# Moving batch 1's values and AVs, holding back GpSimd's weight splits, and adding 18 zero matmuls in a gated cross-attention and expert layer

## The chip, the cores and the metric

One Trainium2 chip, all 8 of its cores, two dies of four cores (0 to 3, 4 to 7). Each core takes 2 of the 16 batches and a copy of every weight; the cores exchange nothing. The metric is device time in microseconds (us) of the slowest core, so a gain counts only as far as the slowest core shares it. TensorE's clock has two levels here, 1.2 and 2.4 GHz; the profile shows them as a granted clock of 0.5 and 1.0.

## The reference, cut to what matters

```python
def xattn(q, k, v, wq, wk, wv, wo):        # 16 heads of 16 columns, causal, 256 rows and keys
    scores = einsum('bhqd,bhkd->bhqk', q @ wq.T, k @ wk.T) / sqrt(16)
    attn = softmax(where(causal, scores, -inf))
    return einsum('bhqk,bhkd->bhqd', attn, v @ wv.T) @ wo.T
def ffn(h, wi, bi, wo, bo, lora_A, lora_B, gate_w, gate_b):
    scores = softmax(h @ gate_w.T + gate_b)            # 8 experts, the best two are taken
    for e in range(8):
        inter = h @ wi.T + bi + (h @ lora_A[e].T) @ lora_B[e].T
        out += count(top_i == e) * val_sum * (relu(inter) @ wo.T + bo)
x = x + tanh(g_xattn) * xattn(layernorm(x), ctx, ctx, ...)
x = x + tanh(g_ffn) * ffn(layernorm(x), ...)
```

x and ctx are 16 x 256 x 256, the hidden width is 1024, the LoRA rank 16, all float32.

## The kernel before, in words

**Data.** A core has 512 tokens, in 2 batches of 2 tiles of 128 rows. Each float32 operand of a matmul is kept as two parts: ScalarE copies it into a rounded part (`_hi`), and GpSimd (for weights) or VectorE (for activations) subtracts to get the rest (`_lo`). A product is then three matmuls, hi by hi, lo by hi and hi by lo (`products`, L426).

**The order of the work.** It is written out by hand in the table `STEPS`. Every engine walks the same table in its own loop and does its part of each step, so a step's place in the table sets its place in four queues at once. The PSUM banks are given out by `banks_of`: a step that fills a bank waits (`wait_free`) until the step that filled it before has been read out (`taken`, counted up by ScalarE or VectorE).

The steps that matter here, with the batch as their second number:

- `kh`, `k`, `q`: the keys' and queries' projections, on TensorE at L426. ScalarE then makes the rounded part, and VectorE the rest (keys: L887, `k_hi_lo`; queries: L890, `q_lo`).
- `v`: the values, 12 matmuls at L426; ScalarE copies them into `v_ones`. `v`, 1 uses bank 7 before.
- `xT`, `x2T`: transposes (L553) of the normalised rows `xn`. `xT`, 1 fills bank 7, which the second half of `k`, 1 held before, so it waits for VectorE's L887 as well as for the normalisation.
- `sc`, n, k: scores of a pair of heads. S is one matmul group whose row maxima VectorE takes (L878); ST is the same scores transposed, with the maxima worked in; ScalarE takes their exponentials (L691, into `early`), and GpSimd zeroes what the causal mask excludes (L1042). A step may have S, ST or both.
- `R`: transposes of 4 heads' maxima (L564), which ScalarE copies (`max_rows`, L714) and VectorE adds into `q_lo` (L899).
- `AV`, b, quad: the probabilities of 4 heads times the values (L579); `raw`: ScalarE's copy of it. `oT` (L590): transposes of that, divided by the sums on VectorE (`att`, L937); `nT` (L596): transposed again, with ScalarE's `c_hi` and VectorE's `c_lo` (L812); `wo`: the output projection (L426), which VectorE adds to x (L948).
- `ln2`: the second layer norm, a chain of small instructions on VectorE (L777 to L806) ending in `xn`, which `x2T` needs. `lg`: the router's logits (L426, 8 columns); `first`, `second`: the two best experts, on VectorE. `a`: LoRA's first product. `m1`, `m2`: transposes of the chosen experts (L626). `base`, `up1`, `up2`, `down`: the expert network (L426 and L446), for `base` with `wi`, for `up1` and `up2` with `wb`.
- `warm`: matmuls of a 128x512 bf16 tile of zeros (`keep_warm`, L420) whose result nobody reads. There are 24 of them at the start and 3 in one step ahead of `x2T`, 0.

**The first layer norm.** VectorE normalises batch 0 at the start and batch 1 in the middle of its queue: statistics (L777) ahead of `q`, 0, and the rest (L783 to L806) at `sc`, 0.

**GpSimd.** Beside the masks it makes every weight's `_lo` (L1019 and L1023) and, at each `k` step, the keys' small extra tiles (L1032). At `k`, 1 it first splits the weights WO and AB.

Of the kernel before, what the change touches and what calls it, by code (L numbers as in the profile page):

```python
# [28 lines left out]
NB = ALL_BATCH // CORES  # L29
T = SEQ // P  # L30
# [38 lines left out]

STEPS = [

# [1 line left out]

# [6 lines left out]
    ("first", 0), ("a", 0), ("second", 0), ("base", 0, 0), ("m1", 0), ("base", 0, 1), ("m2", 0),  # L82

    ("up1", 0, 0), ("oT", 1, 0), ("oT", 1, 1), ("up1", 0, 1), ("up2", 0, 0), ("nT", 1), ("base", 0, 2), ("up2", 0, 1), ("wo", 1),
    ("ln2", 1), ("up1", 0, 2), ("base", 0, 3), ("up1", 0, 3), ("up2", 0, 2), ("down", 0, 0), ("x2T", 1), ("up2", 0, 3), ("lg", 1),
# [13 lines left out]
def banks_of(fill):  # L99

    kind, b = fill[0], fill[1]
    if kind in ("S", "ST"):
        return ((0, 1), (2, 3), (4, 5))[fill[1] % 3 if kind == "S" or fill[1] < 12 else 1 + fill[1] % 2]
    if kind in ("k", "q"):
        return (({"k": 0, "q": 3}[kind] if b == 0 else 6) + fill[2],)
    if kind in ("base", "up1", "up2"):
        return (((1, 2, 3, 1), (7, 0, 2, 3))[b][fill[2]],)
    if kind == "oT":
        return (((7, 7), (5, 6))[b][fill[2]],)
    if kind == "result":  # L110
        return (DOWN_BANKS[b][fill[2]],)
    if kind == "R":
        return (7,)
    return ({"xT": (2, 7), "v": (5, 7), "AV": (6, 6), "nT": (7, 5), "wo": (7, 6), "x2T": (7, 5), "lg": (0, 6), "a": (7, 5),
             "m1": (0, 6), "m2": (7, 5)}[kind][b],)


# [16 lines left out]
def fill_of(step):  # L134

    return step if step[0] in ("S", "ST", "k", "q", "result") else fills_of(step)[0]
# [5 lines left out]
FILL_AT, _count, _last = {}, {}, {}  # L142
for _step in STEPS:
    if _step[0] in NO_FILL:
# [33 lines left out]
def flamingo_layer(nc, x, ctxT, g_xattn, g_ffn, wqT, wkT, wvT, woT, wiT, bi, w2T, bo, abT, bT, gate_b, out):  # L178
    with ExitStack() as ctx:
        def sb(name, shape, dt):  # L180
            return ctx.enter_context(nc.sbuf_tensor(name, shape, dt))

        def sem(name):
            return ctx.enter_context(nc.semaphore(name))

        def pair(name, n, cols):

            return sb(name + "_hi", [P, n, cols], F32R), sb(name + "_lo", [P, n, cols], F32R)

        psum = ctx.enter_context(nc.psum_tensor("psum", [P, 8, 512], F32))  # L190
        bank = [psum[:, i, :] for i in range(8)]


        wv, wo = (pair(n, DK, D) for n in ("wv", "wo"))
# [49 lines left out]
        raw = [cin[:].rearrange("p n (h t) -> p (n h) t", t=SEQ), late[:, 1024:2048].rearrange("p (q t) -> p q t", t=SEQ)]  # L244
# [9 lines left out]
        lg = sb("lg", [P, NB, T, EXPERTS], F32)  # L254
# [18 lines left out]
        xn_ready = sem("xn_ready")  # L273
# [12 lines left out]
        def nth(step):  # L286

            return FILL_AT[fill_of(step)][:2]

        def ps_of(step):  # L290
            return bank[nth(step)[0]]
# [10 lines left out]
        def wait_taken(eng, step):  # L302
            b, n = nth(step)
            eng.wait_ge(taken[b], n)

        def wait_free(eng, step):

            for held in sorted(FILL_AT[fill_of(step)][2]):
                wait_taken(eng, held)
# [104 lines left out]
        def _(pe):  # L414
            mm = nc.tensor.matmul

            def keep_warm(dst, n):

                for _ in range(n):
                    mm(dst[:], zeros[:, 0:P], zeros[:], start=True, stop=True)  # L420
# [109 lines left out]
            def step(s):  # L530
# [10 lines left out]
                    project(kind[0], b, {"kh": ((0, 0), (1, 0)), "k": ((0, 1),), "q": ((0, 0), (0, 1), (1, 0))}[kind])  # L541
                    return
                if kind == "warm":
                    wait_taken(pe, ("S", 15))
                    keep_warm(bank[0], 3)
                    return
                ps = ps_of(s)
                if kind == "xT" or kind == "x2T":
# [98 lines left out]
            pe.wait_ge(consts, 1)  # L647
            for s in STEPS:
                step(s)

        @block.scalar
        def _(act):
# [3 lines left out]
            def split_weight(n):  # L656
                load, dst, stage = weights[n]
                act.wait_ge(w_loaded[load], 16)
                if n in (WK, WQ):
                    copy(into_half(dst[0], 0), as_staged(stage))  # L660
                    copy(into_half(dst[0], 1), as_staged(stage)).then_inc(w_hi, 1)
                    return
                copy(dst[0][:] if n < FFN_PIECES[0] else dst[0], stage).then_inc(w_hi, 1)
# [91 lines left out]
            split_weight(WQ)  # L755
            for s in STEPS:
                if s == ("q", 0):
# [13 lines left out]
        def _(dve):  # L771
# [222 lines left out]
            context_lo(0)  # L994
            for s in STEPS:
                if s == ("q", 0):
# [13 lines left out]
        @block.gpsimd  # L1010
        def _(pool):
            p_ = nc.gpsimd

            def split_weight(n):
                _, dst, stage = weights[n]
                pool.wait_ge(w_hi, n + 1)
                if n in (WK, WQ):
                    for c in range(2):
                        last = p_.tensor_tensor(into_half(dst[1], c), as_staged(stage), into_half(dst[0], c), ALU.subtract)  # L1019
                    last.then_inc(w_lo, 1)  # L1020
                    return
                hi, lo = (part[:] if n < FFN_PIECES[0] else part for part in dst)
                p_.tensor_tensor(lo, stage, hi, ALU.subtract).then_inc(w_lo, 1)  # L1023

            def step(s):
                kind, b = s[0], s[1]
                if kind == "k":
                    for m in range(DK):
                        pool.wait_ge(k_hi_ready, DK * b + m + 1)
                        for i in range(GROUPS):  # L1030
                            at = GROUPS * m + i
                            last = p_.tensor_scalar(k2_one[QUADS * b + at], k2_signed[:, at, :], parity[:, 0:1], sixteenth[:], ALU.mult, ALU.add)  # L1032
                        last.then_inc(ones_ready, 1)
                elif kind == "sc":
                    k = s[2]
                    if k is not None:
                        _, j0 = heads_of(k)
                        wait_taken(pool, ("ST", k))
                        heads = probs[:, k // 2 % PSLOTS, j0 * 3 * P:(j0 + 2) * 3 * P].rearrange("p (j t) -> p j t", j=2)
                        for at in (0, SEQ):  # L1040
                            blk = heads[:, :, at:at + P]
                            p_.affine_select(out=blk, in_=blk, pattern=[[0, 2], [1, P]], compare_op=ALU.is_ge, fill=0.0,  # L1042
                                             base=0, channel_multiplier=-1).then_inc(masked, 1)
                elif kind == "up2" and PAIRS * b + s[2] != LAST_PAIR:
                    n = PAIRS * b + s[2]
                    pool.wait_ge(h_hi_ready, n + 1)
                    p_.tensor_tensor(h_lo[:, slots_of(n), :], hidden[:, n % HSLOTS], h_hi[:, slots_of(n), :], ALU.subtract).then_inc(h_ready, 1)  # L1047

            p_.memset(ident[:], 0.0)
            p_.memset(causal[:], 0.0).then_inc(pool_step, 1)  # L1050
            pool.wait_ge(pool_step, 1)
            p_.affine_select(out=ident[:], in_=ident[:], pattern=[[-1, P]], compare_op=ALU.not_equal, fill=1.0,
                             base=0, channel_multiplier=1)
            p_.affine_select(out=causal[:, 0, :], in_=causal[:, 0, :], pattern=[[-1, P]], compare_op=ALU.is_ge, fill=MASKED,
                             base=0, channel_multiplier=1).then_inc(pool_step, 1)
            pool.wait_ge(pool_step, 2)
            p_.tensor_copy(ident_b[:], ident[:]).then_inc(consts, 1)
            p_.memset(v_ones[:], 1.0).then_inc(consts, 1)
            split_weight(WK)
            split_weight(WQ)  # L1060
            pieces = iter(FFN_PIECES)
            for s in STEPS:
                if s == ("k", 0):
                    split_weight(WV)
                if s == ("k", 1):
                    split_weight(WO)
                    split_weight(AB)
                if s[0] == "sc" and s[1] is not None and 1 <= s[1] <= len(FFN_PIECES):
                    split_weight(next(pieces))
                step(s)  # L1070
# [40 lines left out]
```

## Time and profile before

| | |
|---|---|
| median of 2 runs | 131.52 us (131.46 to 131.57) |
| the profiled execution's own time | 129.85 us |
| its span, first to last instruction of the slowest core (core 3) | 127.2 us |
| the other cores' spans | 123.9 to 126.1 us |
| TensorE busy in the span | 111.8 us (88%) |
| VectorE, ScalarE, GpSimd busy | 79.4, 55.6, 51.7 us |
| DMA traffic | 5.69 MB, nearly all in the first 19 us |

A time in the rows below is counted from the span's start. "Idle before" in square brackets is how long the engine had stood still and what released it. A TensorE row's duration reaches to the end of its last matmul; matmuls overlap, so the next row may start before the one above has ended. One matmul of a stream comes 0.12 us after the one before it at the full clock, for 256 columns.

### The profile page before, as it was taken

To read this page: it belongs to the slowest core of one execution; us is meant where nothing else is said; L and a number is where in the kernel's file an instruction comes from. 1 tells how busy PE (TensorE), PEld (TensorE's weight loads), DVE (VectorE), ACT (ScalarE), POOL (GpSimd) and SP (SyncE) were. 2 spreads that over 40 slices of the span, in tenths; PEclk is the share of its full clock that TensorE was granted. 3 is DMA by queue.
4 is the path that set the end of the run, shared out by engine and by line. 5 is a ranking of instruction groups with operands and counts; after the bars stand their busy time and mean duration, and the time that the engine had idled before them with its cause. 6 is when DMAs were issued, how large, how long until landed. Compare 5 with 4: busy or idle time off the path is not lost.

```text
span 127.2 us, 2769 instructions; the slowest of 8 cores (123.9 to 127.2 us)
## 1 busy us (share of the span) xinstructions
PE 111.8 (88%) x1087; PEld 91.7 (72%) x1087; DVE 79.4 (62%) x216; ACT 55.6 (44%) x101; POOL 51.7 (41%) x74
## 2 busy tenths in 40 slices
PE   6996999289889799989969589999999979999991
PEld 2355998069676455556658249999999969999980
DVE  2850799962433787867625841845699898664462
ACT  4274872330516898757374321106536400365500
POOL 7069796942034999953440400000440610015500
PEclk9999999965877999999999965579999999999999
DMA  3989991100000000000000000000000000002002
GB/s 99 232 249 264 345 305 48 38 0 0 0 5 0 0 3 5 0 8 0 5 0 0 0 5 0 0 0 0 5 0 0 0 3 5 0 0 82 0 0 82
DMA packets 5228, 5.69 MB, mean 45 GB/s; under 512 B 864, under 2 KB 4832, under 8 KB 5216
## 3 DMA queue, kind: packets, MB, share of 16 engines
q1 hardware_dynamic: 5216, 5.52, 14.3%
q8 instruction: 8, 0.13, 0.4%
q14 instruction: 4, 0.03, 0.1%
HBM read 5.00 MB, written 0.52 MB: 43 GB/s over the span
## 4 chain that ended last, share of the span: by engine, by line
PE 64%; DVE 16%; ACT 8%; issue 3%; DMA 3%; POOL 3%; SPq 0%; ACTq 0%
PE psum L426 31%; PE psum L446 8%; PE psum L514 5%; PE psum L579 5%; PE psum L564 3%; PE psum L522 3%; DMA early<-in_wkT 3%; PE psum L527 3%; POOL wk_lo L1019 3%; PE psum L553 2%; DVE q_lo L890 2%; ACT early L691 2%; PE psum L590 2%; ACT wk_hi L654 2%; DVE xn L806 1%
## 5 line engine op out<-in xcount | busy, mean ns | idle before, releaser
L1047 POOL TENSOR_TENSOR h_lo<-late,h_hi 128x512 fp32r<-128x512 f32 x7 | 9.0, 1290 | 39.4 <-DVE h_hi L974 39.4
L749 ACT ACTIVATE late<-psum,bi_sb 128x256 f32<-128x256 f32 x32 | 12.9, 476 | 20.5 <-PE psum L426 20.4
L878 DVE TENSOR_REDUCE neg_max<-psum 128x2 f32<-128x256 f32 (+1 forms) x32 | 16.2, 550 | 7.5 <-PE psum L527 7.4
L1042 POOL TENSOR_SCALAR_AFFINE_SELECT early<-early 128x256 f32<-128x256 f32 x32 | 12.9, 428 | 10.9 <-ACT early L691 10.9
L691 ACT ACTIVATE early<-psum 128x768 f32<-128x768 f32 x16 | 13.0, 812 | 8.1 <-PE psum L514 7.8
L514 PE MATMUL psum<-q,k_hi_lo 32*128 32x256 f32 (+1 forms) x64 | 9.0, 296 | 2.1 <-ACT early L691 1.9
L522 PE MATMUL psum<-k_hi_lo,q 32*128 32x128 f32 (+1 forms) x64 | 10.5, 346 | 0.0
L970 DVE TENSOR_TENSOR late<-late 128x512 f32<-128x512 f32 x8 | 5.9, 741 | 7.2 <-ACT late L749 6.0
L514 PEld LDWEIGHTS psum<-q,k_hi_lo 32*128 32x128 f32 x64 | 6.4, 182 | 5.5 <-issue 5.3
L426 PE MATMUL psum<-xT_hi,wi_hi 128*128 128x256 f32 x32 | 10.1, 316 | 0.0
L426 PE MATMUL psum<-xT_lo,wi_hi 128*128 128x256 f32 x32 | 9.8, 305 | 0.0
L1023 POOL TENSOR_TENSOR wi_lo<-late,wi_hi 128x512 fp32r<-128x512 f32 x4 | 5.1, 1286 | 11.3 <-ACT wi_hi L654 11.3
L426 PE MATMUL psum<-xT_hi,wi_lo 128*128 128x256 f32 x32 | 9.7, 303 | 0.0
L420 PE MATMUL psum<-zeros 128*128 128x512 bf16 x27 | 8.3, 476 | 1.3 <-DVE zeros L980 1.3
L522 PE MATMUL psum<-k_hi_lo,q_lo 32*128 32x128 f32 (+1 forms) x64 | 9.4, 289 | 0.0
L446 PE MATMUL psum<-w_hi,h_hi 128*128 128x256 f32 x32 | 9.2, 289 | 0.1
L426 PE MATMUL psum<-a_hi,wb_hi 128*128 128x256 f32 x32 | 9.2, 289 | 0.0
L446 PE MATMUL psum<-w_lo,h_hi 128*128 128x256 f32 x32 | 9.0, 282 | 0.0
L446 PE MATMUL psum<-w_hi,h_lo 128*128 128x256 f32 x32 | 9.0, 281 | 0.0
L426 PE MATMUL psum<-a_hi,wb_lo 128*128 128x256 f32 x32 | 9.0, 281 | 0.0
L426 PE MATMUL psum<-a_lo,wb_hi 128*128 128x256 f32 x32 | 9.0, 280 | 0.0
L553 PE MATMUL psum<-ident,xn 128*128 128x128 f32 x16 | 3.2, 329 | 5.1 <-DVE k_hi_lo L887 2.9
(159 smaller groups left out, 314.2 us busy)
## 6 DMA issues: line engine op xcount, KB each, us to landing
late<-in_wiT SPq DMA_DIRECT2D x2, 512.0 KB, 8.8
late<-in_w2T SPq DMA_DIRECT2D x1, 1024.0 KB, 12.1
xin<-in_x SPq DMA_DIRECT2D x2, 256.0 KB, 5.1
cin<-in_ctxT SPq DMA_DIRECT2D x2, 256.0 KB, 6.5
late<-in_bT SPq DMA_DIRECT2D x1, 512.0 KB, 9.8
out<-late SPq DMA_DIRECT2D x4, 128.0 KB, 1.7
early<-in_wkT SPq DMA_DIRECT2D x1, 256.0 KB, 4.2
early<-in_wqT SPq DMA_DIRECT2D x1, 256.0 KB, 6.6
```

Of the source, the lines that this page charges most:

```text
L420: mm(dst[:], zeros[:, 0:P], zeros[:], start=True, stop=True)
L426: last = mm(dst, lhs[a](i), rhs[b](i), start=first, stop=True, skip_group_check=True)
L446: last = mm(dst, a[:, slot, t * P:(t + 1) * P], w2[w][:, c, :], start=(c == 0 and k == 0 and t < banks), stop=True, skip_group_check=True)
L514: last = mm(pair_of(("ST", k))[:, j, at], kk[rows, P * t:P * (t + 1)], q[rows, quad, P * t:SEQ], start=(stage == 0), stop=(stage == 3), sk ...
L522: mm(pair_of(("S", n))[:, j, at], q[rows, quad, P * t:P * (t + 1)], k2_hi_lo[rows, quad, 0:P * (t + 1)], start=(stage == 0), stop=False, s ...
L579: last = mm(ps[HSLOT * j:HSLOT * (j + 1), c0 + kt * P:c0 + SEQ], v_ones[:, v0:v0 + HSLOT], src, start=(kt == 0), stop=(kt == 1), skip_grou ...
L691: nc.scalar.activation(dst, pair_of(("ST", k)), ACT.Exp, scale=SCALE).then_inc(taken[nth(("ST", k))[0]], 1)
L749: last = nc.scalar.activation(dst[:, i, :], ps[:, i * SEQ:(i + 1) * SEQ], ACT.Relu, bias=bi_sb[:, c:c + 1])
L878: last = v.tensor_reduce(neg_max[:, quad, j0:j0 + 2, t], pair_of(fill)[:, :, P * t:P * (2 * t + 1)], AX.X, ALU.max, negate=True)
L970: v.tensor_tensor(hidden[:, n % HSLOTS], relu1[:, n % 2], relu2[:, n % 2], ALU.add).then_inc(hidden_ready, 1)
L1042: p_.affine_select(out=blk, in_=blk, pattern=[[0, 2], [1, P]], compare_op=ALU.is_ge, fill=0.0, base=0, channel_multiplier=-1).then_inc(mas ...
L1047: p_.tensor_tensor(h_lo[:, slots_of(n), :], hidden[:, n % HSLOTS], h_hi[:, slots_of(n), :], ALU.subtract).then_inc(h_ready, 1)
```

## The change

It edits the table of steps, one bank, the `warm` step and one wait:

- `v`, 1 goes from behind `R`, 0 to ahead of `xT`, 1, and from bank 7 to bank 4. Bank 4 is filled next by `sc`, 2.
- Batch 1's four AVs go later: `AV`, 1, 0 from ahead of `oT`, 0, 1 to ahead of `nT`, 0; `AV`, 1, 2 and its `raw` from ahead of `wo`, 0 to behind `sc`, None, 14; `AV`, 1, 1 from ahead of `sc`, None, 15 to behind it; and `AV`, 1, 3 from behind `x2T`, 0 to ahead of it. `oT`, 0, 1, `sc`, None, 12 and 13 change places around them.
- A `warm` step now names how many zero matmuls it has and the fill whose bank it may write once that is free. The one with 3 goes, and there are seven: 2 and 2 around `sc`, 4, and 3, 2, 4, 2, 3 between `R`, 7 and `lg`, 0, together 18.
- GpSimd waits ahead of splitting WO and AB until VectorE has written the last of batch 1's normalised rows.

```diff
-    ("sc", 0, None), ("k", 1), ("sc", 1, None), ("xT", 1), ("sc", 2, None), ("q", 1), ("sc", 3, None), ("R", 0), ("v", 1),
-    ("sc", 4, None), ("sc", 5, 0), ("R", 1), ("sc", 6, 1), ...
+    ("sc", 0, None), ("k", 1), ("sc", 1, None), ("v", 1), ("xT", 1), ("sc", 2, None), ("q", 1), ("sc", 3, None), ("R", 0),
+    ("warm", 1, 2, ("S", 4)), ("sc", 4, None), ("warm", 1, 2, ("S", 5)), ("sc", 5, 0), ("R", 1), ("sc", 6, 1), ...
...
-    return ({"xT": (2, 7), "v": (5, 7), ...
+    return ({"xT": (2, 7), "v": (5, 4), ...
...
                 if kind == "warm":
-                    wait_taken(pe, ("S", 15))
-                    keep_warm(bank[0], 3)
+                    wait_free(pe, s[3])
+                    keep_warm(ps_of(s[3]), s[2])
                     return
...
                 if s == ("k", 1):
+                    pool.wait_ge(xn_ready, NB * T)
                     split_weight(WO)
                     split_weight(AB)
```

In the changed kernel every line behind the table has a number 3 higher than before, and behind GpSimd's new wait 4 higher.

TensorE behind `sc`, 1, before: the transposes of batch 1 (`xT`, 1) follow the scores at once.

```order
L527 MATMUL psum<-causal,ident_b 128x2x128 x2
L553 MATMUL psum<-ident,xn 128x128 x4
L522 MATMUL psum<-k_hi_lo,q 128x128 x2
L522 MATMUL psum<-k_hi_lo,q_lo 128x128 x2
L522 MATMUL psum<-k_hi_lo,q 128x256 x2
L522 MATMUL psum<-k_hi_lo,q_lo 128x256 x2
```

The same place after the change, where the values' matmuls (`wv_hi`, `wv_lo` by the context's parts) stand between:

```order
L530 MATMUL psum<-causal,ident_b 128x2x128 x2
L429 MATMUL psum<-wv_hi,c_hi 128x256
L429 MATMUL psum<-wv_lo,c_hi 128x256
...
L429 MATMUL psum<-wv_hi,c_lo 128x256 x4
L556 MATMUL psum<-ident,xn 128x128 x4
L525 MATMUL psum<-k_hi_lo,q 128x128 x2
```

Twelve matmuls of 256 columns have come in ahead of the four transposes.

TensorE from `wo`, 0's end to the logits of batch 0, before (`q,k_hi_lo` and `q_lo,h_hi` are scores, `early,v_ones` an AV, `ab_hi,xT_hi` the logits):

```order
L426 MATMUL psum<-wo_hi,c_lo 128x256 x4
...
L579 MATMUL psum<-early,v_ones 32x256 x4
L579 MATMUL psum<-early,v_ones 32x128 x4
...
L420 MATMUL psum<-zeros 128x512 x3
L553 MATMUL psum<-ident,xn 128x128 x4
L579 MATMUL psum<-early,v_ones 32x256 x4
L579 MATMUL psum<-early,v_ones 32x128 x4
L426 MATMUL psum<-ab_hi,xT_hi 128x8
```

And after, from the last of `wo`, 0 on:

```order
L429 MATMUL psum<-wo_hi,c_lo 128x256 x4
...
L423 MATMUL psum<-zeros 128x512 x2
...
L582 MATMUL psum<-early,v_ones 32x256 x4
L582 MATMUL psum<-early,v_ones 32x128 x4
L423 MATMUL psum<-zeros 128x512 x4
L582 MATMUL psum<-early,v_ones 32x256 x4
L582 MATMUL psum<-early,v_ones 32x128 x4
L423 MATMUL psum<-zeros 128x512 x2
L556 MATMUL psum<-ident,xn 128x128 x4
L423 MATMUL psum<-zeros 128x512 x3
L429 MATMUL psum<-ab_hi,xT_hi 128x8
```

No AV stands between the transposes `x2T` and the logits any more; three of them stand ahead of the transposes, with zero matmuls around them.

GpSimd at `k`, 1 after the change, with its waits (before, the first row reads `[waits w_hi]`):

```order
L1026 TENSOR_TENSOR wo_lo<-early,wo_hi 128x512 [waits w_hi,xn_ready]
L1026 TENSOR_TENSOR ab_lo<-early,ab_hi 128x272 [waits w_hi]
L1035 TENSOR_SCALAR h_lo<-h_hi,parity,sixteenth 128x256 [waits k_hi_ready]
```

The order of GpSimd's own instructions is the same; the one new wait stands ahead of all that follow.

## Rows read from the trace of the kernel before

**Rows 1.** The page's slices, 3.18 us each: busy tenths of TensorE and GpSimd, TensorE's granted clock.

```profile
PE   6996999289889799989969589999999979999991
...
POOL 7069796942034999953440400000440610015500
PEclk9999999965877999999999965579999999999999
```

**Rows 2.** Core 3, TensorE in order of time: start, us, instruction [idle before].

```profile
14.57 1.09 PE L426 MATMUL psum<-xT_lo,wq_hi 128*128 128x256 f32 x8
...
22.57 0.39 PE L527 MATMUL psum<-causal,ident_b 128*128 128x256 bf16 x2
25.89 0.90 PE L553 MATMUL psum<-ident,xn 128*128 128x128 f32 x4 [2.92 <-DVE k_hi_lo L887]
...
30.09 1.91 PE L426 MATMUL psum<-xT_lo,wq_hi 128*128 128x256 f32 x8
...
34.86 0.64 PE L564 MATMUL psum<-ident,neg_max 128*32 128x128 f32 x16 [0.43 <-DVE q_lo L890]
...
41.18 0.64 PE L564 MATMUL psum<-ident,neg_max 128*32 128x128 f32 x16
```

**Rows 3.** Core 3, TensorE in order of time, from `oT`, 0, 0 to `up1`, 0, 0.

```profile
60.87 0.66 PE L590 MATMUL psum<-ident,cin 128*128 128x128 f32 x4
...
65.87 0.65 PE L564 MATMUL psum<-ident,neg_max 128*32 128x128 f32 x16 [0.81 <-DVE c_lo L812]
...
70.72 0.82 PE L420 MATMUL psum<-zeros 128*128 128x512 bf16 x3
73.74 0.99 PE L553 MATMUL psum<-ident,xn 128*128 128x128 f32 x4 [2.19 <-DVE xn L806]
...
76.11 0.38 PE L426 MATMUL psum<-ab_hi,xT_hi 128*128 128x8 f32 x1
...
85.16 0.36 PE L426 MATMUL psum<-a_hi,wb_hi 128*128 128x256 f32 x1
```

**Rows 4.** Core 3, the chain that ended last: the values of batch 1.

```profile
36.10 2.69 PE psum L426 x12
```

**Rows 5.** Span and mean granted clock of core 6.

```profile
core 6: 126.1 us, clock 0.932
```

**Rows 6.** Core 6, TensorE in order of time: `xT`, 1, then `R`, 1, `oT`, 0, 0 and `up1`, 0, 0.

```profile
27.19 0.66 PE L553 MATMUL psum<-ident,xn 128*128 128x128 f32 x4 [2.91 <-DVE k_hi_lo L887]
...
39.85 0.64 PE L564 MATMUL psum<-ident,neg_max 128*32 128x128 f32 x16
...
59.97 0.66 PE L590 MATMUL psum<-ident,cin 128*128 128x128 f32 x4
...
84.16 0.36 PE L426 MATMUL psum<-a_hi,wb_hi 128*128 128x256 f32 x1
```

**Rows 7.** Core 3, VectorE in order of time, batch 0's norm and then batch 1's.

```profile
4.46 0.17 DVE L786 TENSOR_SCALAR norm<-moments 128x2 f32<-128x2 f32 x1
...
19.19 1.15 DVE L786 TENSOR_SCALAR norm<-moments 128x2 f32<-128x2 f32 x1
20.37 0.69 DVE L787 TENSOR_SCALAR norm<-norm 128x2 int32<-128x2 int32 x1
...
22.46 1.12 DVE L806 SCALAR_TENSOR_TENSOR xn<-xin,moments,norm 128x256 f32<-128x256 f32 x2
...
24.44 1.39 DVE L887 SCALAR_TENSOR_TENSOR k_hi_lo<-psum,parity,h_hi 128x512 fp32r<-128x512 f32 x2
```

**Rows 8.** Core 3, GpSimd in order of time, the splits of WO and AB.

```profile
19.03 1.28 POOL L1023 TENSOR_TENSOR wo_lo<-early,wo_hi 128x512 fp32r<-128x512 f32 x1
20.27 0.76 POOL L1023 TENSOR_TENSOR ab_lo<-early,ab_hi 128x272 fp32r<-128x272 f32 x1
```

**Rows 9.** Core 3, VectorE in order of time: the rest of `nT`, 0, and `second`, 0.

```profile
65.13 0.69 DVE L812 TENSOR_TENSOR c_lo<-psum,c_hi 128x512 fp32r<-128x512 f32 x1 [1.38 <-ACT c_hi L654]
...
82.25 0.61 DVE L851 SCALAR_TENSOR_TENSOR diff<-key,tk,one 128x128 f32<-128x128 f32 x2
```

More of the change, by code:

```diff
@@ L74 @@
     ("kh", 0), ("xT", 0), ("k", 0), ("q", 0), ("v", 0), ("kh", 1),
[6 rows of a table removed]
-    ("first", 0), ("a", 0), ("second", 0), ("base", 0, 0), ("m1", 0), ("base", 0, 1), ("m2", 0),
[9 rows of a table added]
     ("up1", 0, 0), ("oT", 1, 0), ("oT", 1, 1), ("up1", 0, 1), ("up2", 0, 0), ("nT", 1), ("base", 0, 2), ("up2", 0, 1), ("wo", 1),
@@ L113, in banks_of @@
         return (7,)
-    return ({"xT": (2, 7), "v": (5, 7), "AV": (6, 6), "nT": (7, 5), "wo": (7, 6), "x2T": (7, 5), "lg": (0, 6), "a": (7, 5),
+    return ({"xT": (2, 7), "v": (5, 4), "AV": (6, 6), "nT": (7, 5), "wo": (7, 6), "x2T": (7, 5), "lg": (0, 6), "a": (7, 5),
              "m1": (0, 6), "m2": (7, 5)}[kind][b],)
```

13 rows, old and new, of the table STEPS are left out of this document.

## The prediction

> **What bounds the kernel now.** I read the slices first, then the cores, then TensorE, VectorE and GpSimd in order of time around each place where the slices show something. TensorE is busy in nine tenths of most slices, so it is the bound nearly everywhere. Its granted clock is full but for two stretches, slices 9 to 13 and 24 to 27, where it is 1.2 GHz instead of 2.4 for most of the time [rows 1]. Each stretch begins just after a slice in which TensorE did little: busy 2 tenths ahead of the first, 5 ahead of the second. So an idle TensorE costs twice here, once as a wait and again as matmuls at half speed. A stream of eight 256-column matmuls takes 1.09 us at the full clock and 1.91 us at half, though nothing else changed [rows 2].
>
> The first quiet place is a wait of 2.92 us ahead of `xT`, 1, let go by VectorE's keys [rows 2]. The second is a wait of 2.19 us ahead of `x2T`, 0, let go by the second layer norm [rows 3]. The slices of all 8 cores have both stretches; core 3 alone has a third dip, which spans the values of batch 1 [rows 1, 4]. The slowest core decides, so I follow core 3 (span 127.2 us in the table above), whose page this is, and core 6 (126.1 us), which reaches `xT`, 1 latest [rows 5, 6].
>
> **Place 1: the values into the wait, and GpSimd's splits later.** `sc`, 1 ends on TensorE at 22.57 + 0.39 = 22.96. Twelve 256-column matmuls come next; at the full clock they take 12/8 of 1.09 minus the overlap, 1.42 us, so TensorE is free at 24.4. Bank 4 is free by then, since query work on it ended well before.
>
> When does `xT`, 1 become ready? VectorE's L786 took 1.15 us for a 128x2 tile and L787 0.69, where the same L786 took 0.17 in batch 0 [rows 7]. Their ends, 20.34 and 21.06, fall with the ends of GpSimd's two splits, 20.31 and 21.03 [rows 8]. With those splits held back, L786 and L787 should take 0.17 each: 1.15 + 0.69 - 0.34 = 1.50 us off VectorE's queue. The normalised rows (1.12 us at 22.46) may also shorten, which I count at 0.2. So `xn` is ready at 23.58 - 1.7 = 21.9. VectorE still does one pair of maxima (the keys start 0.86 us behind the end of `xn`, 24.44 against 23.58) and the keys themselves (1.39) [rows 7], so `xT`, 1's bank is free at 24.2. TensorE is then still at the values; `xT`, 1 starts at 24.4, 1.5 us earlier than 25.89, and no idle slice is left.
>
> The Trainium skill ("SBUF — State Buffer", Who interferes with whom) says the port pair that VectorE and GpSimd share is an exclusive lock and that the loser waits for the whole instruction; it adds that a VectorE instruction with two SBUF inputs also contends with a GpSimd instruction that reads SBUF. The coinciding ends agree with the lock [rows 7, 8]. The second half speaks against the change: the held splits now run from 21.9 to 23.9 and push GpSimd's later work along, and an instruction with two SBUF inputs (L899, `q_lo`) could meet it.
>
> What runs beside the moved splits are the maxima and the keys. The keys took 1.39 us for two beside GpSimd's work [rows 7], and are no slower there than in batch 0, so between 0 and the +1.28 us of one whole split [rows 8] I take 0, which is where the row of the keys lies. Behind the new wait stand the keys' small tiles and the weight pieces; GpSimd is busy for only 13 of the 50 tenths of slices 9 to 13, 25 to 41 us [rows 1], which absorbs a delay of some 2 us.
>
> From `xT`, 1 on at the full clock: transposes 0.6; `sc`, 2 to 25.9 (it now waits for ScalarE's copy of the values, done near 25.0, no loss); `q`, 1 waits for VectorE's rest of `xT` until 26.3, then 3 x 0.95 = 2.85 us, to 29.1; `sc`, 3 beside VectorE's two `q_lo` (1.3 us, the second done at 30.6); `R`, 0 at 30.65 against 34.86. Then two zero matmuls (0.44), `sc`, 4 (0.8), two more (0.44), `sc`, 5 at 32.95 and `R`, 1 at 33.9. The four zero matmuls cost at most 0.9 us; half of it is hidden by the wait for `R`, 0's rows. The 2.69 us of values at half clock [rows 4] have left this place.
>
> So from `xT`, 1 to `R`, 1 it takes 9.5 us, where core 3 took 41.18 - 25.89 = 15.3 and core 6 39.85 - 27.19 = 12.7 [rows 2, 6]. **Gain: core 3 1.5 + 5.8 = 7.3 us; core 6 1.5 + 3.2 = 4.7 us.**
>
> **Place 2: from `oT`, 0, 0 (60.87) to `up1`, 0, 0 (85.16), 24.3 us** [rows 3]; core 6 has 84.16 - 59.97 = 24.2 [rows 6]. On core 3's times:
>
> `sc`, 12, `oT`, 0, 1 (held by VectorE until 62.3), `sc`, 13 and the AV fill to 64.35, where `nT` starts 0.55 us later than before, since it now stands behind the AV. Its rest is ready on VectorE at 66.35, where it was 65.82 [rows 9]. `R`, 7 is 0.5 us late, at 66.4, then three zeros (0.65), which cover the wait for ScalarE's maxima; `wo` starts at 67.55, and the layer norm is 0.45 us late, its first tile at 74.05.
>
> TensorE meanwhile has `sc`, 14, AV, 2 zeros, `sc`, 15, AV, 4 zeros, AV, 2 zeros: 0.6 + 0.8 + 0.44 + 0.6 + 0.8 + 0.87 + 0.8 + 0.44 = 5.35 us after `wo`'s end at 69.2. `x2T` starts at 74.55, 0.8 us later than before. A zero matmul is priced at 0.22 us from the three that took 0.82 to the last one's end [rows 3]. So the fillers cost here; the AV that stood behind `x2T` (1.44 us at half clock) is gone from there.
>
> `x2T` 0.6, three zeros 0.65, logits at 75.8 (before: 76.11). Then at the full clock 12 small matmuls 1.42, `a` 0.7, `base` 1.42, `m1` 0.2, `base` 1.42, which is 5.2 us instead of 8.9. `second` on VectorE ends near 81.0; before, it ended at 82.86 [rows 9], 4.0 us behind the logits' end. So VectorE is late next: `m1`'s products wait for it and `up1`, 0, 0 starts at 81.85, not 85.16. **Gain 3.3 us; the stretch is 21.0 us.** Behind it 42.0 us follow on core 3 (127.2 - 85.2) and on core 6 (126.1 - 84.2) alike, at full clock, untouched.
>
> **Sum.** Core 3: 127.2 - 7.3 - 3.3 = 116.6. Core 6: 59.97 - 4.7 + 21.0 + 42.0 = 118.3. Core 6 becomes the slowest, and the span falls by 127.2 - 118.3 = 8.9 us. The profiled execution took 129.85, so it gives 120.95; the median of the runs shown is 1.67 higher, 131.52, and less 8.9 gives **122.6 us**.
>
> **Rivals**, in the same measure.
>
> A. *The clock still dips late.* From 74.5 to 77 TensorE has transposes, zeros and 8-column matmuls, the thinnest place left. If the clock falls there, what follows runs at half for a few us: about 2 us of the 3.7 us won back by the clock. For it: core 3's third dip shows that one core may fall where seven do not [rows 1]. Against: zeros fill half of the place. 124.6 us.
>
> B. *The clock falls in the gap ahead of `R`, 7, and the fillers then turn against the kernel.* The wait there was 0.81 us [rows 3] and is now one of about 1.4, with no filler in it. At half clock `R`, 7, three zeros and `wo` take 2.2 us longer, then the 5.35 us of scores, AVs and zeros take about 10, and `x2T` comes at 81.5, not 74.55, followed by the old 11.4 us [rows 3]: 11 us back. On core 6 that is 118.3 + 11 = 129.3, or **133.6 us, slower than before**. It decides as soon as one core of eight falls at that place. Against: no clock fell between 60 and 66 before, with the same work in 5.0 us that is now spread over 5.5 [rows 1, 3].
>
> C. *Port relief is not what the rows suggest*, or the later GpSimd work blocks VectorE elsewhere. `xT`, 1 stays at 25.9 behind the values, with 1.5 us of idle. 124.1 us.
>
> D. *Zero matmuls do not hold the clock: the change does not do what it says.* The three ahead of `x2T` did not prevent a fall [rows 3]. Then place 2 is as slow as before plus the fillers at half clock, 5.3 us above the forecast. 127.9 us. Against: 24 zero matmuls start the kernel and the clock is full right behind them [rows 1].
>
> **How the numbers follow.** Forecast 0.60, A 0.13, C 0.09, D 0.09, B 0.09. A measurement of this kernel can tell about 2% from no change, 2.6 us, so faster is below 128.9. Faster: forecast, A, C and two thirds of D, 0.88. Same: the rest of D and two thirds of B, 0.09. Slower: 0.03. Low end: if no core has core 6's late start, the slowest would end at 117.2, and the zeros at place 1 may be free: 119.8. High end: D, 127.9; only B lies outside.
>
> **What would show it.** Right: granted clock full on all cores from 24 to 34 and through place 2; L786 in batch 1 at 0.17 us; `xT`, 1 with nearly no idle before it, near 24.4; `x2T` waited for by nothing; `m1`'s products late behind `second`. Wrong: any core at 0.5 between 60 and 85, L899 or the keys longer, or scores `sc`, 5 to 15 slower because GpSimd has fallen behind.

## The result, and the profile after

| | before | after |
|---|---|---|
| median of all runs shown | 132.23 us (10 runs, 128.51 to 134.59) | 120.6 us (11 runs, 120.23 to 121.29) |
| the profiled execution | 129.85 us | 120.94 us |
| its spans, slowest and fastest core | 127.2, 123.9 us | 119.2, 116.3 us |
| TensorE busy (slowest core) | 111.8 us | 107.3 us |

The time is 0.937 of before, 95% interval 0.932 to 0.941. That ratio leaves out executions of before in which one die ran slower than the other, which is why it is nearer to 1 than the two medians are.

The page of core 3, which was the slowest again. The slices are now 2.98 us each:

```profile
PE   5984999998898799989959999999999799999991
...
POOL 6029929099379999825520400002504400034400
PEclk9999599999999999999999999999999999999999
```

Both stretches of low clock [rows 1] are gone. What is left is one slice near 13 us, where TensorE waits for its first weights. In the same execution core 1 had its one low stretch elsewhere (its page):

```profile
PE   5989879989897889899689999999999799999991
...
PEclk9999999999999999999958999999999999999999
```

The cores of that execution, first to last instruction and mean granted clock:

```profile
core 0: 117.4 us, clock 1.000
core 1: 119.0 us, clock 0.986
core 2: 117.1 us, clock 1.000
core 3: 119.2 us, clock 0.986
core 4: 116.3 us, clock 1.000
```

Five of the six cores that never left the full clock need 116.8 to 117.4 us, and the sixth 116.3. The two that left it for 3.4 us need 119.0 and 119.2. So one low stretch costs a core about 1.8 us now, and by the mean clocks (0.983 or 0.986) every one of the changed kernel's executions had at least one such core, and none had one below 0.983.

VectorE on core 3, in order of time, over batch 1's first layer norm (for [rows 7]):

```profile
21.28 0.17 DVE L789 TENSOR_SCALAR norm<-moments 128x2 f32<-128x2 f32 x1
21.48 0.17 DVE L790 TENSOR_SCALAR norm<-norm 128x2 int32<-128x2 int32 x1
...
23.06 0.88 DVE L809 SCALAR_TENSOR_TENSOR xn<-xin,moments,norm 128x256 f32<-128x256 f32 x2
23.86 1.01 DVE L881 TENSOR_REDUCE neg_max<-psum 128x2 f32<-128x256 f32 x2
24.79 1.40 DVE L890 SCALAR_TENSOR_TENSOR k_hi_lo<-psum,parity,h_hi 128x512 fp32r<-128x512 f32 x2
...
34.25 0.49 DVE L902 SCALAR_TENSOR_TENSOR q_lo<-q_lo,parity,max_rows 128x256 fp32r<-128x256 f32 x1 [0.34 <-ACT max_rows L717]
```

1.15 and 0.69 us have become 0.17 and 0.17 on this core and five more. On cores 1 and 6 L789 took 0.30 us, and on core 1 L790 took 0.50, beside GpSimd's small key tiles. Beside the split of WO, which now runs from 24.02 to 25.31, the keys take 1.40 us, where they took 1.39 [rows 7].

TensorE on core 0, a core at full clock throughout, in order of time (for [rows 2, 3]):

```profile
22.75 0.39 PE L530 MATMUL psum<-causal,ident_b 128*128 128x256 bf16 x2
22.90 0.36 PE L429 MATMUL psum<-wv_hi,c_hi 128*128 128x256 f32 x1
...
24.40 0.60 PE L556 MATMUL psum<-ident,xn 128*128 128x128 f32 x4
...
28.45 1.09 PE L429 MATMUL psum<-xT_hi,wq_lo 128*128 128x256 f32 x8
...
31.10 0.64 PE L567 MATMUL psum<-ident,neg_max 128*32 128x128 f32 x16 [0.57 <-DVE q_lo L893]
...
34.61 0.64 PE L567 MATMUL psum<-ident,neg_max 128*32 128x128 f32 x16
...
54.16 0.66 PE L593 MATMUL psum<-ident,cin 128*128 128x128 f32 x4
...
59.68 0.64 PE L567 MATMUL psum<-ident,neg_max 128*32 128x128 f32 x16 [1.41 <-DVE c_lo L815]
...
68.10 0.60 PE L556 MATMUL psum<-ident,xn 128*128 128x128 f32 x4
...
75.40 0.35 PE L429 MATMUL psum<-a_hi,wb_hi 128*128 128x256 f32 x1 [0.26 <-DVE a_lo L967]
```

The transposes of batch 1 (24.40) and of `x2T` (68.10) have no wait before them any more, on any core. The wait ahead of `R`, 7 has grown from 0.81 [rows 3] to 1.41 us.

### The profile page after: what moved, and what is told of

Same layout as the page of the kernel before. It is cut to its first block, busy times and chain, and to the rows that moved or that the text cites. A ratio compares the mean times of both kernels' runs of the same rounds, so it can differ in the third digit from the quotient of the medians.

```text
span 119.2 us, 2800 instructions; the slowest of 8 cores (116.3 to 119.2 us)
## 1 busy us (share of the span) xinstructions
PE 107.3 (90%) x1102; PEld 86.3 (72%) x1102; DVE 76.6 (64%) x216; ACT 55.4 (46%) x101; POOL 51.0 (43%) x74
## 4 chain that ended last, share of the span: by engine, by line
PE 73%; DVE 9%; ACT 6%; DMA 4%; POOL 3%; issue 3%; SPq 0%; ACTq 0%
PE psum L429 33%; PE psum L449 9%; PE psum L517 6%; PE psum L582 5%; DMA early<-in_wkT 4%; PE psum L525 4%; PE psum L423 4%; PE psum L530 4%; PE psum L567 4%; POOL wk_lo L1022 3%; PE psum L556 2%; PE psum L593 2%; ACT wk_hi L657 2%; DVE key L833 2%; ACT early L694 1%
## 5 line engine op out<-in xcount | busy, mean ns | idle before, releaser
L423 PE MATMUL psum<-zeros 128*128 128x512 bf16 x42 | 12.3, 433 | 1.3 <-DVE zeros L983 1.3
L525 PE MATMUL psum<-k_hi_lo,q 32*128 32x128 f32 (+1 forms) x64 | 9.8, 325 | 0.3 <-issue 0.3
L429 PE MATMUL psum<-xT_hi,wi_hi 128*128 128x256 f32 x32 | 9.2, 288 | 0.0
L429 PE MATMUL psum<-xT_lo,wi_hi 128*128 128x256 f32 x32 | 9.0, 280 | 0.0
L429 PE MATMUL psum<-xT_hi,wi_lo 128*128 128x256 f32 x32 | 9.0, 280 | 0.0
L423 PEld LDWEIGHTS psum<-zeros 128*128 128x128 bf16 x42 | 4.1, 108 | 6.8 <-issue 3.5
L525 PE MATMUL psum<-k_hi_lo,q_lo 32*128 32x128 f32 (+1 forms) x64 | 8.9, 272 | 0.0
L815 DVE TENSOR_TENSOR xT_lo<-psum,xT_hi 128x512 fp32r<-128x512 f32 x4 | 2.8, 692 | 7.2 <-ACT xT_hi L657 7.1
## 6 DMA issues: line engine op xcount, KB each, us to landing
late<-in_bT SPq DMA_DIRECT2D x1, 512.0 KB, 10.2
```

The source lines that it names most:

```text
L429: last = mm(dst, lhs[a](i), rhs[b](i), start=first, stop=True, skip_group_check=True)
L525: mm(pair_of(("S", n))[:, j, at], q[rows, quad, P * t:P * (t + 1)], k2_hi_lo[rows, quad, 0:P * (t + 1)], start=(stage == 0), stop=False, s ...
```

## The experiments

Each kernel was timed against the kernel before; the ratio is to that. Where two changed kernels are compared, it is by their own times, since they vary less than the kernel before does. Kernels 1 to 4, 5 to 8 and 9 to 12 ran on three different chips, with the kernel before beside them but without the changed kernel, so a few tenths of a us between two of them can be the chip's. A low stretch that the text places in time is one of the profiled execution, seen in the granted clock.

The time of the slowest core mixes two things: how long a core takes at the full clock, and whether some core fell. To part them, the table takes every core of every execution: the mean span of those whose mean granted clock was 0.996 or more ("at full clock" below), and how many of all lay under 0.99, so that they fell somewhere.

| kernel | mean span at full clock | cores that fell, of all |
|---|---|---|
| the changed kernel | 117.0 us | 19 of 96 |
| 1, 2 | 118.7, 119.1 us | 14, 26 of 32 |
| 5, 6 | 117.8, 116.7 us | 19, 13 of 32 |
| 7, 8 | 117.3, 116.9 us | 0, 1 of 32 |
| 11, 12 | 118.2, 117.1 us | 1, 7 of 32 |

In kernels 3, 4 and 9 every core fell, in kernel 10 all but one.

**1. Without GpSimd's wait.**

```diff
-                    pool.wait_ge(xn_ready, NB * T)
```

> The changed kernel without GpSimd's new wait, so that WO and AB are split beside the first layer norm of batch 1 again. Theory (the two engines take turns at what they share, and VectorE's queue sets when batch 1's transposes can start): L789 and L790 are back at about 1.15 and 0.69 us on most cores, the transposes wait about 1.5 us behind the values, and the time is 121.6 to 122.4 us against 120.6. Rival (the wait does nothing, TensorE's values cover VectorE's delay, or the delayed GpSimd work costs as much later): 120.3 to 120.9 us.

Measured: 122.86 us (122.17 to 123.73), ratio 0.941 (0.925 to 0.958). That is 2.3 us above the changed kernel and a little above what the theory gave. Core 0, VectorE and TensorE in order of time:

```profile
20.77 1.15 DVE L789 TENSOR_SCALAR norm<-moments 128x2 f32<-128x2 f32 x1
21.95 0.69 DVE L790 TENSOR_SCALAR norm<-norm 128x2 int32<-128x2 int32 x1
```

```profile
27.46 0.66 PE L556 MATMUL psum<-ident,xn 128*128 128x128 f32 x4 [1.37 <-DVE k_hi_lo L890]
```

The durations are back, and with them a wait of 1.4 us. At full clock a core takes 1.7 us longer (118.7 against 117.0). The rest of the 2.3 us is the clock: 3 of 8 cores had a low stretch that began between 27 and 30 us, where no core of the changed kernel had one.

**2. The values back behind `R`, 0.**

```diff
-    ... ("sc", 1, None), ("v", 1), ("xT", 1), ...  ("sc", 3, None), ("R", 0),
+    ... ("sc", 1, None), ("xT", 1), ...  ("sc", 3, None), ("R", 0), ("v", 1),
-    "v": (5, 4)
+    "v": (5, 7)
```

> The changed kernel with batch 1's values back behind R, 0 and in bank 7, all else as changed. Theory (place 1 gains by filling an idle TensorE, and the clock there needs that work): TensorE idles about 1.2 us ahead of the transposes, the values take 1.4 us later plus up to 0.6 for their bank, and some cores fall to the lower clock there: 122.0 to 124.5 us. Rival (the earlier normalisation alone made the gain, and the values may stand anywhere): 120.3 to 121.2 us.

Measured: 124.59 us (123.65 to 125.14), ratio 0.960 (0.948 to 0.971), just above the theory's 122.0 to 124.5. The wait ahead of the transposes was 1.2 us on the slowest core (core 6; the views of waits):

```profile
PE psum L556 <- DVE k_hi_lo L890: 1.2, 1, 1.2
```

and 6 of 8 cores had a low stretch that began between 24.7 and 29 us. Where the values stand matters, in two parts of like size: the six cores that kept the full clock took 119.1 us, 2.1 more than in the changed kernel, and the other 1.9 us of the 4.0 are the clock.

**3. No zero matmuls at either place.**

```diff
                     wait_free(pe, s[3])
-                    keep_warm(ps_of(s[3]), s[2])
```

> The changed kernel with none of its 18 zero matmuls (the 24 at the start stay). Theory (the zeros hold the clock at place 2 and cost less than the fall): x2T starts about 0.8 us earlier, but the clock falls around it on most cores, and logits to base take 3 to 4 us longer: 122.5 to 125 us. Rival (moving the AVs is enough for the clock, the zeros only cost): 119.0 to 120.3 us and a full clock.

Measured: 127.36 us median of 5 (125.45 to 135.59), above the theory's 122.5 to 125 and without a ratio, so only the place of the loss is read from it, not its size. The profiled execution took 125.45 us. Its core 3 (the slices, 3.07 us each):

```profile
PEclk9999999999755599999976995599999999999999
```

All 8 cores had a low stretch that began near 70 us, five one near 60 as well (from 60 to 63 us), and two one of 10 us from 32. Where the zeros had been, TensorE now stood still: on core 0 for 0.80 us ahead of the last AV, whose mask GpSimd was still making, and for 0.78 us ahead of the logits. Moving the AVs is not enough; the zeros hold the clock at place 2 on every core, and at place 1 on two of eight.

**4. The kernel before with GpSimd's wait alone.**

```diff
                 if s == ("k", 1):
+                    pool.wait_ge(xn_ready, NB * T)
                     split_weight(WO)
```

> The kernel before with only GpSimd's new wait. Theory: L786 and L787 at 0.17 us, the idle time ahead of batch 1's transposes falls from 2.9 to about 1.2 us, worth 1.7 us, and 1 to 3 us more on cores whose clock then does not fall at place 1: 2 to 4 us under the kernel before. Rival (the wait is worth nothing by itself): within 0.7 us of the kernel before.

Measured: 126.9 us (126.34 to 127.13), ratio 0.976 (0.967 to 0.985): 2.4%, some 3.1 us. On core 3 the two instructions took 0.17 us each:

```profile
19.89 0.17 DVE L786 TENSOR_SCALAR norm<-moments 128x2 f32<-128x2 f32 x1
20.09 0.17 DVE L787 TENSOR_SCALAR norm<-norm 128x2 int32<-128x2 int32 x1
```

Only 2 of 8 cores fell near 26 us, where before all 8 did. One line that moves 2 us of another engine's work is worth more than the 1.7 us that it takes off the queue (by the interval, 1.9 to 4.3 us), because the shorter wait also saves the clock. Place 2 was lost on all cores, as before. Three cores fell near 12 us and four between 61 and 63 us, where in the profiled execution of before one and none did.

**5. The AVs back in their places, 14 zeros around them.**

```diff
-    ("R", 6), ("sc", None, 11), ("oT", 0, 0), ("sc", None, 12), ("oT", 0, 1), ("sc", None, 13), ("AV", 1, 0), ("nT", 0), ("R", 7),
-    ("warm", 0, 3, ...), ("wo", 0), ("ln2", 0), ("sc", None, 14), ("AV", 1, 2), ("raw", 1, 0), ("warm", 0, 2, ...), ("sc", None, 15),
-    ("AV", 1, 1), ("warm", 0, 4, ...), ("AV", 1, 3), ("raw", 1, 1), ("warm", 0, 2, ...), ("x2T", 0), ("warm", 0, 3, ...), ("lg", 0),
+    ("R", 6), ("sc", None, 11), ("oT", 0, 0), ("AV", 1, 0), ("oT", 0, 1), ("sc", None, 12), ("nT", 0), ("sc", None, 13), ("R", 7),
+    ("warm", 0, 3, ...), ("AV", 1, 2), ("raw", 1, 0), ("wo", 0), ("ln2", 0), ("sc", None, 14), ("warm", 0, 2, ...), ("AV", 1, 1),
+    ("sc", None, 15), ("warm", 0, 6, ...), ("x2T", 0), ("warm", 0, 3, ...), ("AV", 1, 3), ("raw", 1, 1), ("lg", 0),
```

> The changed kernel with batch 1's four AVs in their old places and the 14 zero matmuls of place 2 kept around them (3 behind R, 7; 2; 6 ahead of x2T; 3 behind it). Theory (the AVs, moved into the wait for x2T, are part of what holds the clock): TensorE idles 0.8 us ahead of x2T, the clock falls there on some cores, 121.3 to 123 us. Rival (the zeros alone hold it, the places of the AVs are worth nothing): 120.0 to 120.9 us, no falls behind 64 us.

Measured: 123.0 us (121.72 to 124.2), ratio 0.940 (0.932 to 0.948). By the time the theory holds (121.3 to 123), by its reason it does not: TensorE did idle 0.96 us ahead of `x2T`, but no core fell there. Cores 1 and 5 fell at 60 to 62 us, just behind `R`, 7. Core 5, TensorE in order of time:

```profile
59.66 0.64 PE L567 MATMUL psum<-ident,neg_max 128*32 128x128 f32 x16 [0.81 <-DVE c_lo L815]
60.24 1.44 PE L423 MATMUL psum<-zeros 128*128 128x512 bf16 x3
61.61 1.51 PE L582 MATMUL psum<-early,v_ones 128*32 128x256 f32 x16
63.05 0.58 PE L429 MATMUL psum<-wo_hi,c_hi 128*128 128x256 f32 x1
```

Cores 1 and 4 also lost the clock near 11 us, which this edit does not touch: core 1, the slowest at 122.3 us, for 6.8 us there and 3.4 at 62. So the two longest runs (124.1 and 124.2 us, each with one core at a mean clock of 0.958) owe most of their excess to something else, and the other two, 121.7 and 121.9, are the better measure. At full clock a core took 117.8 us, against 117.0 in the changed kernel. So the AVs' places are worth 0.8 us while the clock holds. They bear on the clock too, as 19 of 32 cores fell against 19 of 96, but at which place the added ones fell is not shown. What makes a core fall behind `R`, 7 stays open, and the length of the wait there does not tell it: with 0.8 us, 2 of 8 cores fell here, 4 in kernel 4, 3 in kernel 9 and none in the kernel before; with 1.4 us, 1 in the changed kernel and none in kernel 10.

**6. Without the four zeros of place 1.**

```diff
-    ("warm", 1, 2, ("S", 4)), ("sc", 4, None), ("warm", 1, 2, ("S", 5)), ("sc", 5, 0), ...
+    ("sc", 4, None), ("sc", 5, 0), ...
```

> The changed kernel without the four zero matmuls around sc, 4. Theory (they are priced at 0.4 to 0.9 us and buy the clock on the one core in several that would fall between 30 and 40 us): most runs 120.6 to 121.8 us, with a fall near 31 us on one or two cores of some runs. Rival (they are not needed): 119.8 to 120.3 us and no fall near there.

Measured: 121.75 us (120.82 to 122.99), ratio 0.943 (0.933 to 0.953). Core 4 of the profiled execution, the slices (3.01 us each):

```profile
PEclk9999999999955579999999999999999999999999
```

That is a low stretch from 33.3 to 43.5 us, on one core of eight. It cost that core about 3.4 us: its span was 120.4 us, and the cores at full clock took 115.7 to 117.4. The slowest core of this execution was another, core 1 (121.2 us), with 6.8 us low near 11 and 3.4 at 62, which this edit does not touch; so the measured time says little about the four zeros. The other three runs each had a core with some 10.2 us at the lower clock by its mean (0.957), but a mean does not say where, and core 1 here has the same mean from two other stretches. No execution of the changed kernel had such a core. So the four zeros cost 0.3 us at full clock (117.0 against 116.7) and keep cores from falling (13 of 32 fell without them, 19 of 96 with them). That the place is theirs, near 33 us, one traced core shows.

**7. Nine zeros more, in the two waits in which cores still fell.**

```diff
                     if part == (1, 0):
+                        if kind == "k" and b == 0:
+                            keep_warm(bank[6], 4)
                         pe.wait_ge(w_lo, place + 1)
...
-    ("nT", 0), ("R", 7),
+    ("nT", 0), ("warm", 0, 5, ("up1", 0, 0)), ("R", 7),
```

> The changed kernel with 9 zero matmuls more, in the two waits where some core still fell: 4 ahead of the wait for wk's rest (near 10 us) and 5 between nT, 0 and R, 7 (a wait of 1.4 us). Theory (each of the changed kernel's runs has a core that loses about 1.9 us in one of these): no core below full clock, the slowest core like the others, 118.9 to 119.8 us. Rival (falls there come from something else, or the zeros delay what follows): 120.3 to 121.3 us.

Measured: **119.5 us (119.37 to 119.98), ratio 0.923 (0.917 to 0.930)**, and its slowest run is faster than the changed kernel's fastest, 120.23. Cores 1 and 3 of the profiled execution:

```profile
core 1: 116.2 us, clock 1.000
...
core 3: 117.7 us, clock 1.000
```

By the mean clocks (0.996 and more) no core was low for more than 0.9 us in any of its four runs. At full clock it is no faster than the changed kernel (117.3 against 117.0): all of its gain is that no core falls. It is the version that beats both kernels.

**8. The same with four zeros fewer ahead of `x2T`.**

```diff
-    ("AV", 1, 1), ("warm", 0, 4, ...), ("AV", 1, 3), ("raw", 1, 1), ("warm", 0, 2, ...), ("x2T", 0)
+    ("AV", 1, 1), ("warm", 0, 2, ...), ("AV", 1, 3), ("raw", 1, 1), ("x2T", 0)
```

> As e7_gaps_filled, and with 4 fewer zero matmuls ahead of x2T (2 instead of 4, and none instead of 2). Theory (the transposes are held only by TensorE's own queue there, about 0.8 us behind the norm): 0.6 to 0.9 us below e7_gaps_filled where the clock holds. Rival (the clock falls without them): 120.5 to 122.5 us with falls near 70 us.

Measured: 119.63 us (119.14 to 120.75), ratio 0.925 (0.917 to 0.932), not to be told from kernel 7. The fastest of its runs is the fastest of all, 119.14; in the slowest one core spent 3.3 us at the lower clock. Neither theory: where the clock held its runs took 119.14 to 119.69, not 0.6 to 0.9 us below kernel 7. Core 0 shows why: `x2T` starts 7.98 us behind `R`, 7, where kernel 7's core 0 took 8.43, so only 0.45 of the 0.87 us of zeros was won. The last AV now waits 0.41 us for GpSimd's mask:

```profile
66.31 0.86 PE L585 MATMUL psum<-early,v_ones 128*32 128x256 f32 x16 [0.41 <-POOL early L1048]
67.09 0.66 PE L559 MATMUL psum<-ident,xn 128*128 128x128 f32 x4
```

At full clock its cores are 0.3 us faster than kernel 7's (116.9 against 117.3), too little to show in the median when one core in four runs falls.

**9. Place 1 alone, and 10. place 2 alone**, each on the kernel before (in words, since the rows are those of the change's diff):

```diff
+    place 1: ("v", 1) ahead of ("xT", 1), bank 4, GpSimd's wait, 2 + 2 zeros around ("sc", 4, None); the rest as before
+    place 2: the steps from ("sc", None, 11) to ("second", 0) as changed, with 14 zeros; the rest as before
```

> The kernel before with place 1 of the change alone: the values moved and in bank 4, GpSimd's wait, the four zeros around sc, 4; batch 1's AVs and the 3 zeros ahead of x2T as before. Theory (place 1 was worth 4.7 us on the core that starts latest and 7.3 at most, and place 2's loss stays): no fall between 16 and 60 us, all cores fall for 7 to 10 us from about 66, spans 119 to 122, time 123 to 125 us. Rival (the places are not independent: without place 2 nothing is kept): over 127 us.

> The kernel before with place 2 of the change alone: batch 1's AVs moved and 14 zeros between R, 7 and lg, 0. Theory (place 2 is worth 2 to 3.3 us): all cores fall near 26 us as before and none from 68 on; 2 to 4 us under the kernel before, 126 to 129 us. Rival (the zeros hold nothing by themselves, or cost as much as they bring): within 1 us of the kernel before.

Measured: place 1 alone 122.98 us (122.62 to 123.89), ratio 0.952 (0.944 to 0.961). No core fell between 16 and 58 us, and every core did from 66 to 70 on, three of them also near 59. Place 2 alone 129.22 us median of 11 (126.34 to 136.69), ratio 0.988 (0.979 to 0.997), some 1.6 us below before, less than the theory's 2 to 4. Core 0 of it, the slices (3.18 us each):

```profile
PEclk9999999965775555999999999999999999999999
```

It is the mirror image: full clock from 51 us on, on all cores, but place 1's loss on all of them, on this core 20 us of low clock between 26 and 50, twice the 10 us that the worst core of before had there. With place 1 mended, place 2 is worth more: 122.98 - 120.6 = 2.4 us. The product of both ratios is 0.941, close to the 0.937 of the whole change; within the intervals, each about 0.9% to either side, the two places add up.

**11. Four zeros more ahead of `x2T`**, to kernel 7:

```diff
-    ("warm", 0, 4, ("up1", 0, 0)), ("AV", 1, 3)
+    ("warm", 0, 8, ("up1", 0, 0)), ("AV", 1, 3)
```

> As e7_gaps_filled with 8 instead of 4 zero matmuls in the block between the last AVs ahead of x2T. Theory (the transposes are held by TensorE's queue, 0.22 us for each zero): x2T 0.87 us later on every core, 120.2 to 120.6 us. Rival (there is slack behind x2T): 119.4 to 119.8 us.

Measured: 120.72 us (120.11 to 122.14), ratio 0.932 (0.925 to 0.939), 1.2 us above kernel 7 where 0.9 was expected. The cores at full clock give the 0.9: 118.2 against 117.3 us, and on core 0 `x2T` starts 9.24 us behind `R`, 7 instead of 8.43. So there is no slack there: each zero matmul more ahead of `x2T` costs about its own length, 0.2 us. Fewer than kernel 7 has gain only half of that (kernel 8).

**12. Kernel 7 without the four zeros near 10 us.**

```diff
-                        if kind == "k" and b == 0:
-                            keep_warm(bank[6], 4)
```

> As e7_gaps_filled without its 4 zeros near 10 us, so with the 5 between nT, 0 and R, 7 only. Theory (the falls at the start are most of what e7 took away): a core loses 1.9 us near 12 us in most runs, 120.2 to 121 us. Rival (the late gap was what mattered): 119.3 to 119.8 us.

Measured: 121.25 us (120.33 to 122.37), ratio 0.935 (0.926 to 0.945). In the profiled execution no core fell behind 18 us; three fell near 11, two of them for 7 us. Core 1, the slices (3.02 us each):

```profile
PEclk9998559999999999999999999999999999999999
```

By the ratios kernel 12 lies 1.2% above kernel 7, about 1.5 us. Their intervals overlap slightly (0.917 to 0.930 and 0.926 to 0.945), but no run of kernel 12 reaches kernel 7's slowest (120.33 against 119.98). Kernel 12 is not faster than the changed kernel (120.6 us, 0.937), so the five zeros ahead of `R`, 7 alone won nothing that shows, and the four at the start account for most, perhaps all, of what kernel 7 won. The four without the five were not run.

## Why the prediction came out, and where its steps missed

The measured 120.6 us lies inside 119.8 to 127.9, and 2.0 us below the forecast of 122.6. The two mechanisms that it priced, TensorE's idle time at two places and the clock behind it, are what the runs show. In the profiled executions the fall is 129.85 - 120.94 = 8.9 us, the forecast's sum to the tenth; of the 2.0 us, 1.67 are what it added to get from the profiled execution to the median, and 0.34 that the changed kernel's median lies below its profiled run. Before, the runs lay above the profiled one; most likely because where and for how long a core fell varied more.

That the sum agrees to the tenth is luck. A core at full clock took 117.4 us, where the forecast's core 3 had 116.6; the slowest had a low stretch of 1.8 us on top, which the forecast did not have and whose place in its sum core 6's late start took, 118.3 - 116.6 = 1.7 us. So the slowest span fell by 127.2 - 119.2 = 8.0 us, not 8.9, and the other 0.9 lies outside the spans (129.85 - 127.2 = 2.65 us before, 120.94 - 119.2 = 1.74 after), for a reason that stays open. The low end, 119.8, does not follow from the terms beside it either: 117.2 and the 4.3 us from span to median make 121.5, and 120.6 with the 0.9 us of zeros taken off.

- **The port.** Held to the hundredth on six of eight cores: 0.17 and 0.17 us. The moved splits met no instruction that they slowed: on core 3 they were over at 26.05 us, L902 ran at 34.25 and took 0.49, and the keys took 1.40. The price of 0 for the move was right. The Trainium skill ("SBUF — State Buffer", Who interferes with whom) says that a VectorE instruction with two SBUF inputs contends with a GpSimd instruction that reads SBUF. The traces of the changed kernel do not test it on L902, which ran long after the moved splits.
- **`xT`, 1 without a wait.** Right: on core 0 the values start at 22.90 and `xT`, 1 at 24.40, 1.50 us for the forecast's 1.42, with no wait ahead of it, nor on any other core.
- **From `xT`, 1 to `R`, 1.** The mis-sized term: 9.5 us forecast, 34.61 - 24.40 = 10.2 measured. 0.45 of it lies ahead of `R`, 0 (6.70 us against 6.25: `q`, 1 started 0.2 later and its stream took 3.03 us, not 2.85), and 0.25 in the zeros and scores behind it (3.51 against 3.25).
- **Place 2.** Forecast 21.0 us from `oT`, 0, 0 to `up1`, 0, 0; measured 75.40 - 54.16 = 21.24. The wait of 1.4 us ahead of `R`, 7, `x2T` held by TensorE's own queue, and `m1`'s products as what is late next (0.26 us, L967) all came out. The 42.0 us behind it are 117.4 - 75.4 = 42.0.
- **The slowest core.** Forecast: core 6, at 118.3 us, for its late start. The number was close (119.2), the core was not: core 6 took 117.4. The prediction misread the slices when it said that core 3 alone has a third dip. Core 6 of before has one too, near 12 us, and it is what made it late:

```profile
PEclk9997699995999999999999955589999999999999
```

That low stretch falls on different cores in different executions, in the changed kernel's profiled one on core 3. The prediction took it for a property of core 6, and so had no term and no rival for it.
- **Rival A.** It did not happen: in the profiled execution no core was below the full clock between 64 and 115 us.
- **Rival B.** Its event happened, on core 1, as did the prediction's own sign of being wrong (a core at 0.5 between 60 and 85), and its price was wrong by six times. The forecast had the clock stay down through the AVs and zeros, 11 us. Core 1 in three windows:

```profile
54.00:59.90 5.90, 4.33 (x52) 3.02 (x51) 2.89 (x7) 3.37 (x5) 2.94 (x8) 1.00 0.01 3
59.90:63.30 3.40, 3.40 (x25) 2.34 (x26) 0.69 (x2) 0.48 (x1) 0.00 (x0) 0.50 0.00 0
63.30:70.00 6.70, 6.70 (x83) 3.99 (x83) 4.64 (x16) 2.69 (x4) 1.53 (x4) 1.00 0.01 2
```

The columns are the length, the busy time of TensorE, its weight loads, VectorE, ScalarE and GpSimd, and the granted clock, then DMA. The clock was back before the end of `wo`, and the span was 119.0 us. So "it decides as soon as one core falls" was wrong too; it cost about 1.8 us.
- **Rivals C and D.** C would have cost 1.5 us; taking the port relief away cost 2.3, the clock being part of it (experiment 1). D is refuted: without the zeros all cores fall at place 2, with them none at `x2T` (experiments 3 and 10). The prediction priced C's 1.5 us as a wait alone; experiments 1, 2 and 4 show that they come together: these waits took some cores' clock with them.

## What to carry to other kernels

Where TensorE is the bound and its clock can fall, look for each place with little TensorE work and ask what the clock does in the slices behind it; the wait itself may be the smaller part. Put real work of the kernel there first, free the engine that the wait is for second, and fill the rest with matmuls of zeros where the wait is longer than they are: there they cost little (nine more zeros cost 0.3 us at full clock in kernel 7), while ahead of an instruction that is already late each costs its full length (kernel 11). With eight cores a rare fall is a common one for the slowest core, so read every core and several executions before calling a place safe.

## What was not expected of the hardware

- The same wait at the start (0.9 us for ScalarE's first context part and 1.1 for `wk`'s rest on core 3) makes some cores fall near 11 to 12 us in some executions and none in others. With four zero matmuls in it, 0.9 us in all, none of the profiled executions of kernels 7, 8 and 11 has such a fall, and no core of kernel 7's four runs fell at all; one core in one of four runs of kernels 8 and 11 each did, at a place not on record.
- A low stretch that begins near 33 us (kernel 6) lasted 10.2 us and cost the core only 3.4 us; one of 3.4 us at dense work cost 1.8. One reason is that the scores there wait for ScalarE part of the time even at full clock: core 0 of that execution waited for it for 1.2 us in all over the same work, core 4, at the lower clock, for 0.5.
